# Two transformer layers in one kernel: scratch reads with uniform rows, halves swapped by ScalarE, reciprocals in parts, division on GpSimd, and L0 attention scored by query tile and head pair

### What is the reference?

```python
# layer 0, attention: 16 heads of 16, 4 key/value heads, window, a sink of one logit per head
q, k = rope(x @ wq), rope(x @ wk); v = x @ wv
s = where(abs(i - j) <= 64, q @ k.T / sqrt(16), -inf)
o = softmax(concat([s, sink]))[..., :-1] @ v
x = layernorm(x + o @ wo)
# layer 0, FFN: int8 weights with scales, 1024 wide
x = layernorm(x + qmatmul(silu(qmatmul(x, w_gate)) * qmatmul(x, w_up), w_down))
# layer 1, attention: 16 heads of 16, causal, rope, biases
x = layernorm(x + causal_attention(x @ w_qkv.T + b_qkv) @ w_out.T + b_out)
# layer 1, FFN: top 2 of 16 experts (256 -> 176 -> 256) and a shared expert
x = layernorm(x + moe(x))
```

### Which lines change?

Seven things are changed.

1. The column orders of `wq`, `wk`, `w_qkv` and the row order of `wo` are changed on the host, so that the scratch reads have one stride for all 48 (or 16) rows. In L0, K and V are mixed in the columns of the kv block, so that block is rotated, split and written with all its 128 rows.
2. `swap` is gone. ScalarE writes `swap_sb` itself from PSUM in two activations of 64 partitions; GpSimd's `rotated` multiplies by cosines and by sines; VectorE only adds.
3. `den` has two buffers, and the reciprocal is made in four parts of 128 columns (`invert`): slots 0 to 3 of the even steps in L0 (a step after the read), slots 6 to 9 of the odd steps in L1. `divide` and `o_low` move to GpSimd: slot 5 and slot 0 of the next step in L0, slot 10 and slot 2 of the next step in L1. `o_high` follows at slot 7 (L0) and slot 0 (L1).
4. L0's raw scores go by query tile: eight items of a band product and two 128-query matmuls of 192 or 256 keys, eight `maxima`, four-matmul `shift_tr` as in L1.
5. L0's scores go by head pair: one matmul for two heads and one key tile, where before it was two for one head and two key tiles.
6. SP's order in a step is `read`, `send_shift`, `o_read_in`, `write`, `o_write`. The loads of `w_raw` 1 to 3 and of `x` batches 2 and 3 move to ScalarE's queue. `w13` comes in 16 transfers, at slots 3, 7 and 11 of the steps from 12 on.
7. `o_product` of the attention in L0 (`proj_tiles`) comes a step later, and the end of the attention is put to other `m` of the FFN's batch 0, and for batch 3's tiles to `b = 1` and `b = 2`.

The core of the diff:

```diff
+def inverted_chunk(l, s):
+
+    if l == 0:
+        return (s - 6) // 2 if s >= 6 and s % 2 == 0 else None
     return (s - 5) // 2 if s >= 5 and s % 2 else None
 
 
 def split_chunk(s):
 
-
-    if s >= 7 and s % 4 == 3:
-        return (s - 5) // 2
-    return (s - 6) // 2 if s >= 6 and s % 4 == 2 else None
-
-
-def proj_tiles(s):
-
-    b, k = divmod(s - 8, NG)
+    return (s - 6) // 2 if s >= 6 and s % 2 == 0 else None
+
+
+def proj_tiles(l, s):
...
+                    q_rows = q_dram[0][b, gg // 2].rearrange("r (e l j) t -> l (r e) (j t)", e=HD, l=2)
+                    k_rows = k_dram[0][b, 0].rearrange("r (e h) t -> h (r e) t", e=HD)
...
-                rows = o_dram[l, g].rearrange("(j s d) t -> s j d t", s=2, d=HD)
+                rows = o_dram[l, g].rearrange("(j s d) t -> s d j t", s=2, d=HD)
                 sp.wait_ge(*o_written[g % 2][l].ge(16 * (g // 2 + 1)))
-                if c >= 1:
-                    sp.wait_ge(*divided[l].ge(c))
                 if c >= 2:
                     sp.wait_ge(*ol_put[l].ge(c - 1))
                 sp.dma_start(o_pack[l][at, c % 2, :], rows[0]).then_inc(o_read[c % 2][l].sem, 16)
-                sp.dma_start(den[l][at, :], rows[1]).then_inc(o_read[c % 2][l].sem, 16)
-
-            for n in range(N_KINDS[0]):
-                swap(0, n)
-                if n >= 1:
-                    write(0, n - 1)
+                sp.dma_start(den[l][at, c % 2, :], rows[1]).then_inc(o_read[c % 2][l].sem, 16)
...
+                    if 1 <= s <= ALL_G:
+                        send_shift(l, s - 1)
...
+            def rotated(l, n):
+
                 pool.wait_ge(*raw_put[l].ge(n + 1))
                 if n < 2:
-                    pool.wait_ge(tables_in.sem, 32)
+                    pool.wait_ge(tables_in.sem, 16)
                 if n >= 2:
                     pool.wait_ge(*lo_put[l].ge(n - 1))
-                pool.tensor_tensor(out=rope_sb[0:rows, n % 2, :], in0=raw_sb[0:rows, n % 2, :], in1=rot[0:rows, 0, :],
+                pool.tensor_tensor(out=rope_sb[:, n % 2, :], in0=raw_sb[:, n % 2, :], in1=rot[:, 0, :],
                                    op=ALU.mult).then_inc(cosd[l].sem, 1)
+                pool.tensor_tensor(out=swap_sb[:, n % 2, :], in0=swap_sb[:, n % 2, :], in1=rot[:, 1, :],
+                                   op=ALU.mult).then_inc(sined[l].sem, 1)
...
+            def divide(l, c):
+
+                pool.wait_ge(*inverted[l].ge(NT * (c + 1)))
+                pool.wait_ge(*o_read[c % 2][l].ge(64 * (c // 2 + 1)))
+                pool.tensor_tensor(out=o_pack[l][:, c % 2, :], in0=o_pack[l][:, c % 2, :], in1=den[l][:, c % 2, :],
+                                   op=ALU.mult).then_inc(divided[l].sem, 1)
+
+            def o_low(l, c):
+
+                pool.wait_ge(*oh_put[l].ge(c + 1))
+                pool.tensor_tensor(out=ol[l][:, c % 2, :], in0=o_pack[l][:, c % 2, :], in1=oh[l][:, c % 2, :].bitcast(F32),
+                                   op=ALU.subtract).then_inc(ol_put[l].sem, 1)
...
+                    if i == 0 and split_chunk(s - 1) is not None:
+                        o_low(0, split_chunk(s - 1))
                     for at, n in before:
                         if i == (4 if at == 5 else 2):
                             block_low(0, n)
                     for at, n in blocks:
                         if i == at + 2:
-                            cosines(0, n)
+                            rotated(0, n)
                     if g >= 0 and i % GH == GH - 1 and i // GH < N_PARTS[0]:
                         keep(0, g, i // GH)
+                    if i == 5 and c is not None:
+                        divide(0, c)
...
+                    if i == 10 and inv is not None:
+                        divide(1, inv)
+                    if i == 2 and c is not None:
+                        o_low(1, c)
+                    if i in (3, 7, 11) and s >= 12 and 3 * (s - 12) + i // 4 < E:
+                        load_up(3 * (s - 12) + i // 4)
...
+                halves = (slice(0, P // 2), slice(P // 2, P))
+                for here, there in (halves, halves[::-1]):
+                    if l == 0:
+                        act.activation(swap_sb[here, n % 2, :], ps[there, bank, :], ACT.Copy)
+                    else:
+                        m = BLOCK_COLS[1][KINDS[1][n % N_KINDS[1]]] // P
+                        act.activation(swap_sb[here, n % 2, :], ps[there, bank, :], ACT.Identity, bias=bias_col[there, m:m + 1])
...
+            raw = (wqkv0, wo0, wqkv1, wo1)
+            for i in range(1, 4):
+                act.dma_start(w_raw[i][:], raw[i].rearrange("(k p) n -> p k n", p=P)).then_inc(w_in[i].sem, 16)
...
+            def invert(l, c, i):
+
+                if i == 0:
+                    dve.wait_ge(*o_read[c % 2][l].ge(64 * (c // 2 + 1)))
+                at = slice(i * P, (i + 1) * P)
+                dve.reciprocal(den[l][:, c % 2, at], den[l][:, c % 2, at]).then_inc(inverted[l].sem, 1)
...
+                    m0 = k0 - (t * P - HALF_WINDOW)
+                    pe.matmul(dst, ident_b[:], band[:, m0:m0 + n].unsqueeze(1).to_broadcast([P, mh, n]),
+                              start=True, stop=False, skip_group_check=True)
...
+                for jj in range(mh):
+                    k = j * mh + jj
+                    ins = pe.matmul(dst[:, jj, :], qT[l][r][0:RAW_ROWS[l], k if l == 0 else k % 2, t * P:(t + 1) * P],
+                                    kT0[r][0:RAW_ROWS[0], k0:k0 + n] if l == 0 else kT1[r][0:RAW_ROWS[1], k, k0:k0 + n],
+                                    start=False, stop=True, skip_group_check=True)
...
+                    kt = PARTS[0][p][h // 2][0]
+                    q0, n = key_tile_queries(0, kt)
+                    ins = pe.matmul(ps[:, 2 + item % 2, 0:2 * n].rearrange("p (h n) -> p h n", h=2), kT0[r][:, kt * P:(kt + 1) * P],
+                                    qT0[r][:, h % 2 * 2:h % 2 * 2 + 2, q0:q0 + n], start=True, stop=True, skip_group_check=True)
...
                     if b == 0:
-                        if m == 4:
-                            o_product(0, last, 7)
-                        if m == 5:
+                        if m == 1:
+                            o_product(0, last - 2, 7)
+                        if m == 2:
+                            summed_by(0, STEPS_OF_ATTENTION)
+                            x1_turn(NT, 6)
+                        if m == 3:
                             pe.wait_ge(*summed[0].ge(last))
-                            o_product(0, last + 2, 6)
+                            x1_turn(NT + 2, 7)
                         if m == 6:
-                            pe.wait_ge(*summed[0].ge(last + 2))
-                            x1_turn(NT, 7)
+                            pe.wait_ge(*xf_lo.ge(NT - 1))
+                            o_product(0, last, 6)
                         if m == 7:
-                            pe.wait_ge(*summed[0].ge(last + 4))
-                            x1_turn(NT + 2, 6)
-                    if 1 <= b < B - 1 and m < 2:
-                        if b == 2:
-                            pe.wait_ge(*v_put[1].ge(m + 1))
-                        x1_turn((b + 1) * NT + 2 * m, 7 - m)
+                            pe.wait_ge(*xf_lo.ge(NT))
+                            o_product(0, last + 2, 7)
+                    if b in (1, 2) and 3 - b <= m < 5 - b:
```

### Where does the old version spend its time?

The page is one execution under the profiler, slowest core; times in us unless marked ns, Lnnn a source line. Parts: engine busy times, 40 slices in busy tenths (PEclk is TensorE's granted clock), DMA queues, the critical chain, the costliest instruction groups (busy, mean ns, idle before and its releaser), DMA issues.

```text
span 968.8 us, 17441 instructions
## 1 busy us (share of the span) xinstructions
PE 744.6 (77%) x6353; PEld 556.6 (57%) x6353; DVE 536.0 (55%) x1201; ACT 397.1 (41%) x856; POOL 424.2 (44%) x676
## 2 busy tenths in 40 slices
PE   5469897879877999888968669763884279899946
PEld 3246565647555887765645445542553257789935
DVE  5324435655534645567556656553752358699924
ACT  2114433434444455434635435340561134367503
POOL 5456543644443578754325134260245151055511
PEclk9679997989977999999979789885986569799968
DMA  4944442442115001324425324365117210245452
GB/s 135 305 109 132 112 134 61 111 142 78 52 58 114 1 1 56 106 112 148 159 77 193 113 88 146 127 179 203 66 56 197 45 68 20 59 140 157 141 196 87
DMA packets 57291, 108.55 MB, mean 112 GB/s; under 512 B 10100, under 2 KB 24184, under 8 KB 55576
## 3 DMA queue, kind: packets, MB, share of 16 engines
q1 hardware_dynamic: 47776, 80.69, 27.2%
q0 software_dynamic: 6688, 23.30, 7.8%
q10 hardware_dynamic: 2744, 3.45, 1.0%
HBM read 49.86 MB, written 43.43 MB: 96 GB/s over the span
## 4 chain that ended last, share of the span: by engine, by line
PE 37%; DMA 21%; DVE 17%; POOL 9%; issue 6%; ACT 4%; SPq 4%; ACTq 1%; POOLq 0%; DVEq 0%
DMA den<-turned_o 13%; PE ps L2022 6%; DVE den L1484 5%; PE ps L1998 5%; PE ps L2039 4%; PE ps L1880 3%; PE ps L2008 2%; DMA kT<-stack_k 2%; PE ps L2153 2%; POOL fT L920 2%; PE ps L1901 2%; ACT prob L1145 2%; PE ps L2170 2%; PE ps L2423 2%; PE ps L2336 2%
## 5 line engine op out<-in xcount | busy, mean ns | idle before, releaser
L1472 DVE TENSOR_REDUCE negmax<-ps 128x3 f32<-128x480 f32 (+6 forms) x272 | 163.0, 613 | 170.7 <-PE ps L1998 108.5
L1145 ACT ACTIVATE prob<-ps 128x448 f32<-128x448 f32 (+2 forms) x320 | 164.7, 531 | 219.0 <-PE ps L2022 217.1
L2022 PE MATMUL ps<-qT,kT 128*128 128x256 f32 (+4 forms) x512 | 141.0, 346 | 31.3 <-ACT prob L1145 29.4
L2022 PEld LDWEIGHTS ps<-qT,kT 128*128 128x128 f32 x512 | 88.0, 201 | 91.3 <-issue 53.1
L868 POOL TENSOR_TENSOR carry_p<-neg_half 128x1 f32<-128x1 f32 x80 | 17.7, 221 | 237.9 <-ACT prob L1145 237.6
L873 POOL TENSOR_SCALAR_AFFINE_SELECT prob<-prob 128x512 f32<-128x512 f32 (+1 forms) x192 | 111.2, 608 | 0.0
L2004 PE MATMUL ps<-causal_q,ident_b 128*128 128x128 bf16 (+2 forms) x176 | 47.1, 268 | 66.6 <-DVE negmax L1472 64.9
L1484 DVE RECIPROCAL den<-den 128x512 f32<-128x512 f32 x16 | 53.6, 3352 | 68.9 <-DMA den<-turned_o 68.9
L2008 PE MATMUL ps<-kT,qT 126*128 126x128 f32 (+3 forms) x256 | 91.2, 409 | 0.0
L1998 PE MATMUL ps<-kT,qT 127*32 127x160 f32 (+2 forms) x2048 | 89.1, 306 | 0.0
L2039 PE MATMUL ps<-prob,v_aug 128*32 128x256 f32 (+4 forms) x1024 | 84.0, 438 | 2.7 <-POOL prob L873 2.7
(11 more groups left out here) (244 smaller groups left out, 1525.2 us busy)
## 6 DMA issues: line engine op xcount, KB each, us to landing
stack_q<-hi_sb SPq DMA_DIRECT2D x16, 512.0 KB, 3.3
turned_o<-oT SPq DMA_DIRECT2D x32, 256.0 KB, 2.0
swap_sb<-raw_sb SPq DMA_DIRECT2D x48, 128.0 KB, 2.7
qT<-stack_q SPq DMA_DIRECT2D x16, 384.0 KB
qT<-stack_q SPq DMA_DIRECT2D x32, 192.0 KB
kT<-stack_k SPq DMA_DIRECT2D x32, 192.0 KB
xs_sb<-slot_x SPq DMA_DIRECT2D x47, 129.0 KB, 2.1
w_sb<-in_w POOLq DMA_DIRECT2D x4, 1408.0 KB, 18.1
```

What stands on the lines that cost most here:

```text
L1145: act.activation(prob[l][:, part % PROB_BUFS, i % GH, 0:cols], ps[:, 2 + n % 2, 0:cols], ACT.Exp, scale=SCALE).then_inc(exped[l].sem, 1)
L1472: dve.tensor_reduce(out=dst, in_=ps[:, k % 2, 0:m * n].rearrange("p (h n) -> p h n", n=n), axis=AX.X, op=ALU.max, negate=True).then_inc(ma ...
L2022: ins = pe.matmul(ps[:, 2 + item % 2, col:col + n], keys, qT[l][r][:, h if l == 0 else h // 2, q0:q0 + n], start=True, stop=True, skip_gro ...
```

### How fast was the old version?

| what | value |
|---|---|
| median of 3 runs (lowest to highest) | 970.44 us (968.32 to 973.38) |
| profiled execution, its own time | 970.62 us |
| its span, first to last instruction | 968.8 us |
| TensorE's mean granted clock | 0.864 |
| busy: PE, DVE, ACT, POOL | 744.6, 536.0, 397.1, 424.2 us |

### Faster or slower?

Faster: a run takes 7.4% less time than it did.

The changed kernel takes 899.24 us (median of 4 runs, 895.21 to 903.03) against 971.27 for the kernel before, a ratio of 0.926 with a 95% interval of 0.9211 to 0.9308. That is inside the range and 35 us above the forecast of 864. It is the time of the rival in which the reads stay long, but the reads do not stay long; the missing 35 us are elsewhere.

A forecast was written before the change was run, and what follows sets the result against it. TensorE's instructions were taken to bound L0 attention, and VectorE's row maxima, held by den reads and reciprocals, L1. Terms -11, -19, -14, +1, -52, -11 sum to -106: 970.6 to 864.6, by the median 864; range 822 to 902.

The forecast's parts named there:

- the rival in which the reads stay long: Scratch reads: uniform rows do not shorten them and the L1 wait persists; about 900 us, chance 0.13.
- The rule that stood beside the sum: Scratch reads: den read lasts about as long as the write, L1 odd steps lose nothing; 5 us less than the sum.
- L0 gain: Thirteen L0 attention steps: 12.5 us per step, -1.5 each, -19 us in all (-36 to 0).
- The L1 term: Ten L1 steps: the 57.3 us maxima wait goes, +5 for late landings and reciprocals; -52 us (-35 to -67).
- All stay under 12: L0 steps: GpSimd at 9.4 and ScalarE at 7.3 us per step stay under 12.
- Rival three: GpSimd's queue: 82 us of added products and divisions hold keep back, scores stop; +40, 905 us, chance 0.10.
- The tail: L1's tail: last read of 15.38 falls to about 3 us, division on GpSimd +1; -11 us (-5 to -20).
- The start: Startup: loads leave SP's queue, two thirds of TensorE's 16.2 us kT wait gained; -11 us (0 to -16).

The follow-up runs named there:

- the second profile: Changed kernel with q and k scratch reads written as 6 outer rows of 8, which join to the same 48 rows; 899.63 us, ratio 0.9226.
- the undoing: Changed kernel with swap transfers back on SP, one ScalarE copy per block and the sine product on VectorE; 875.86 us, ratio 0.9057.

### Why was the prediction right, and where its sizes were wrong?

**Right in sign and mechanism for the reads.** The `den` waits in L1 were named as the largest thing, and the uniform o rows as what shortens the reads, to about 3 us: 2.65 to 3.55 in five of the six in the loop. Both directions of the experiment show that the rows count, -31 in the kernel before and +16 in the changed one. That they alone make it 3 us is not so: the same rows land in 5.4 us right behind the reads of q and k. The rule that stood beside the sum, of the Trainium skill's page DMA: Bandwidth & Descriptors (section Why a DMA increments its semaphore by 16 and not by 1), is that the outermost dimensions of the two patterns set how many engines carry a transfer. By that rule, 4 outer rows should be slower than 16, and the traces agree: 4.71 to 6.49 against 2.65 to 3.55 us for the same bytes at the same place in the queue. No run shows the engines themselves, and 8 outer rows for q and k were not measurably slower than 48.

**That 899 lies in the range is in part luck.** The upper end was set at 902 to take in the rival of long reads, and this rival's mechanism did not occur. What brought the time there is an L0 gain 13.5 us above its forecast and gains some 47 us below theirs in the other stages.

**L0 was undersized.** A plain step takes 8.20 us where 8.7 was worked out, and the average 11.5 where 12.5 was. TensorE went from 2442 instructions to 990 in this stage and its busy time from 156.6 to 127.2 us, 29.4 of the 32.5 gained. Raw scores by tile and scores by pair were not undone singly, so their shares stay open. Nor were the second `den` buffer, the reciprocal in parts and the division on GpSimd; all that shows of them is that VectorE's `den` wait in this stage, 11.4 us before, is gone.

**The L1 term failed on the time of issue.** The prediction said "The read must then land within about 3 us of its issue", counted from a slot 6 at 5.6 us, and priced only a late landing of 1 us. The wait in SP's queue that it names, `send_shift`, was not priced. `shift_out` stands behind a block's copies on ScalarE, so the issue came at 8.4 us in step 5. TensorE stood, busy 2.72 of the 5 us from 450 to 455, and ran at the lower clock level behind it: the row of 453 to 460 has 0.50, which is 1.2 of 2.4 GHz. Putting the read first gave 18 of the missing 25 us in this stage (13.5 against the second profile).

**The second part cost some 20 us.** The prediction gave it 0.9 us a step in L0, some 12 us, for a `keep` held back on GpSimd, and nothing in the L1 steps. "All stay under 12" is the step that failed: ScalarE's two more copies and GpSimd's sine product were compared with a step's length as sums. Their place in the queues is what counted. The durations were right (1.33 for 1.37, and 0.684 us per copy of half the partitions):

```profile
L793 POOL TENSOR_TENSOR swap_sb<-swap_sb,rot 128x512 f32<-128x512 f32 x28 | 37.2, 1327 | 0.0
L1439 DVE TENSOR_TENSOR rope_sb<-rope_sb,swap_sb 128x512 f32<-128x512 f32 x28 | 31.4, 1122 | 32.7 <-POOL swap_sb L793 32.7
L1068 ACT ACTIVATE swap_sb<-ps,bias_col 64x512 f32<-64x512 f32 x32 | 21.9, 684 | 5.9 <-PE ps L1859 5.3
L1072 ACT ACTIVATE raw_sb<-ps,bias_col 128x512 f32<-128x512 f32 x16 | 11.0, 688 | 0.2
```

In L1 the exponentials stood behind 2.1 us of copies per block in place of 0.7, and TensorE's wait for them is what the undoing shortens (27.9 to 9.4 us in the two stages of attention steps). VectorE stood 32.7 us before its adds, but 18.2 of it at the start and 13.8 between the two stages; in L0 steps 2 to 14 it was 0.7, and in L1 steps 5 to 14 no such wait is listed. Rival three ("POOL becomes the bound", 905) was near in time, but its mechanism is not there: TensorE waited 5.5 us in all for masked exponentials (2.7 before), and the undoing shows ScalarE's share as the larger.

**The tail had another cause.** -11 was given to the rows; the read of 15.38 became 15.35. It lies beside four `w2` loads, and moving these took it off the chain. The o rows alone, in the kernel before, seem to shorten it to 6.85 us, but there the loads were issued with the write ahead of it, and that write took the time. The write and the read, in the kernel before and with the o rows alone:

```profile
738.28 5.98 DMA turned_o<-oT
744.84 15.38 DMA den<-turned_o
...
719.54 12.58 DMA turned_o<-oT
732.70 6.85 DMA den<-turned_o
```

From the write's start to the read's landing that is 21.9 and 20.0 us, and 20.2 in the changed kernel. The prediction read such a cause for the 24.31 us read beside `w13`, and not for this one.

**The start** took the wrong wait for its term. The 16.2 us are TensorE's wait for the `kT` of group 0, whose read was issued ahead of the `w_raw` and `x` loads (at 28.7 us, the loads from 30.1); the wait for group 1, behind these loads, was 11.5. That one did go. The prediction also named GpSimd as next, without looking at what stood in its queue: the 11.6 us of `rest_of_weights`, which had lain hidden behind the `kT` read of group 1 and now give TensorE 10.4 us of waiting for maxima. -3.9 for -11; moved ahead of the loop it frees 6.8.

### What carries over to other kernels?

A transfer's duration is not its arrival: before counting on a read, follow what its issue waits for, through every queue that stands ahead of it, down to the engine that releases it. An engine with room in its sum can still be the wrong place for an instruction, if what stands behind it in order is what TensorE waits for; here moving work from the transfer queue to two half-idle engines cost about 20 of the 93 us that the rest of the change gained. Where a long read lies beside bulk loads, moving the loads can be worth more than the read's pattern; where it is long by itself, look at its outer rows and at the reads issued just ahead of it.

### What did the runs show of the hardware?

A copy of half the partitions takes ScalarE as long as one of all: 684 against 688 ns. A reciprocal of 128 columns takes 932 ns where 512 took 3352, so four parts cost 3.73 us for 3.35:

```profile
L1484 DVE RECIPROCAL den<-den 128x512 f32<-128x512 f32 x16 | 53.6, 3352 | 68.9 <-DMA den<-turned_o 68.9
L1461 DVE RECIPROCAL den<-den 128x128 f32<-128x128 f32 x64 | 58.6, 932 | 27.2 <-DMA den<-turned_o 27.2
```

The same add of VectorE takes 0.68 to 0.69 us while GpSimd runs nothing, up to 1.18 beside a mask of exponentials on GpSimd, and up to 1.70 beside a product or difference of 128 x 512 there, in both kernels. Its median is 692 ns before and 1110 after, where it comes just behind GpSimd's sine product and so more often beside GpSimd's next instruction. The row of the median, one add beside GpSimd's `block_low` (which runs from 64.82 for 1.26 us) and one beside nothing:

```profile
L1439 DVE TENSOR_TENSOR rope_sb<-rope_sb,swap_sb x28: 627/1110/1695, 19.8 to 547.6; 128x512 f32<-128x512 f32 x28
...
64.97 1.66 DVE L1439 TENSOR_TENSOR rope_sb<-rope_sb,swap_sb 128x512 f32<-128x512 f32 x1 [9.66 <-POOL swap_sb L793]
...
341.81 0.69 DVE L1439 TENSOR_TENSOR rope_sb<-rope_sb,swap_sb 128x512 f32<-128x512 f32 x1 [2.56 <-POOL swap_sb L793]
```

And the issue of a q or k read in L1 takes SP 0.39 and 0.42 us at the median with 48 uniform rows, where it took 0.70 with 6 by 8, and 0.65 with 8 by 6; one of each of the first two:

```profile
485.92 0.69 SPq L613 DMA_DIRECT2D kT<-stack_k  x1
...
440.35 0.42 SPq L592 DMA_DIRECT2D kT<-stack_k  x1
```
